# A fused image and text encoder: last sums for two tiles at once, the rank sums of a turn in another PSUM bank, and another order of steps

## The edit

Four things. (1) The last sums go by two tiles: GpSimd's addition, VectorE's three operations and the two semaphores between engines count pairs, and the load of a tile waits until the pair that used its buffer is summed. (2) The rank sums of all turns but the last go to c2, the image stage's third bank, instead of r1. Route's step 0 no longer waits for `slot_ready`; instead step 5 of route waits until c2's reader (`kdiag_ready` or `h_ready`) is done and until the slots of the turn before are, and image's step 5, the next to write c2, waits for `slot_ready`. (3) The table of times is another. (4) The 16-expert pieces in which weights are split into high and low parts were hung behind image steps 1, 3, 6 and 8; now they are four steps of the table.

```diff
-    image = {0: 0.00, 1: 1.68, 2: 2.60, 3: 4.15, 4: 4.68, 5: 5.04, "evT": 8.10, 6: 7.51, "embA": 9.13, "embB": 8.92, 7: 8.95, 8: 9.74, 9: 11.24}
-    attend = {0: 11.99, 1: 13.11, 2: 14.49, 3: 15.93, 4: 17.46, 5: 18.48, "5b": 19.63, 6: 21.25, 7: 21.44, 8: 22.26}
-    route = {0: 24.47, 1: 24.67, 2: 24.83, "2b": 27.20, 3: 27.75, 4: 28.72, 5: 32.59, 6: 33.53, 7: 40.55}
+    image = {0: 0.00, 1: 1.34, 2: 2.34, 3: 4.28, 4: 5.49, 5: 6.72, "evT": 7.34, 6: 7.52, "embA": 8.34, "embB": 9.00, 7: 8.42, 8: 9.97, 9: 10.45}
+    attend = {0: 11.59, 1: 12.69, 2: 13.58, 3: 16.11, 4: 17.07, 5: 17.78, "5b": 19.62, 6: 20.58, 7: 21.32, 8: 21.71}
+    route = {0: 23.54, 1: 24.24, 2: 25.53, "2b": 26.26, 3: 27.93, 4: 29.61, 5: 31.77, 6: 32.79, 7: 32.82}
+    weights = {0: 2.81, 1: 4.49, 2: 5.23, 3: 11.53}
...
+def passed(step, at):
+    return sum(s[:2] == step for s in ORDER[:ORDER.index(at)])
...
-        WEIGHT_STEPS = {("image", k, t): 4 * (t - 3) + j - 3 for t in range(3, TURNS) for j, k in enumerate((1, 3, 6, 8))
-                        if 0 <= 4 * (t - 3) + j - 3 < len(staged)}
+        def piece(step, turn):
+            i = 4 * (turn - 3) + step - 3
+            return i if 0 <= i < len(staged) else None
...
+        def counts_bank(turn):
+            return c2 if turn < TURNS - 1 else r1
...
# SyncE, load_tile(k)
-                at(sp, "sum_ready", k - SLOTS_T + 1)
+                at(sp, "sum_ready", (k - SLOTS_T) // 2 + 1)
...
# GpSimd
-            for k in range(TURNS * TILES):
-                pool.wait_ge(S[f"yt_in{k % SLOTS_T}"], 16 * TILE_LOADS[k])
-                last = yt[:, k % SLOTS_T, TOPK - 1, :]
-                pool.tensor_tensor(last, last, h2[:, k, :], ALU.add).then_inc(S["h2_added"], 1)
+            for k in range(0, TURNS * TILES, 2):
+                for j in range(2):
+                    pool.wait_ge(S[f"yt_in{(k + j) % SLOTS_T}"], 16 * TILE_LOADS[k + j])
+                last = yt[:, k % SLOTS_T:k % SLOTS_T + 2, TOPK - 1, :]
+                pool.tensor_tensor(last, last, h2[:, k:k + 2, :], ALU.add).then_inc(S["h2_added"], 1)
...
# ScalarE, store_tile(k)
-                act.wait_ge(S["sum_ready"], k + 1)
+                act.wait_ge(S["sum_ready"], k // 2 + 1)
...
# VectorE, route step 6
-                    own.link(v.tensor_tensor(slotv[:, :, :], r1[:, 0:TILES * E]...
+                    own.link(v.tensor_tensor(slotv[:, :, :], counts_bank(turn)[:, 0:TILES * E]...
...
# VectorE, add_up(k), now called for every second k
-                rows, o = yt[:, k % SLOTS_T, :, :], ot[:, k % SLOTS_T, :]
-                own.link(v.tensor_tensor(rows[:, 0:2, :], rows[:, 0:2, :], rows[:, 2:4, :], ALU.add))
-                own.link(v.tensor_tensor(o, rows[:, 0, :], rows[:, 1, :], ALU.add))
-                dve.wait_ge(S["bias_done"], 2 * (k // BT) + k % BT // 2 + 1)
-                b = bank[(k // 2) % 6]
-                v.tensor_tensor(o, o, b[:, k % 2 * D:(k % 2 + 1) * D], ALU.add).then_inc(S["sum_ready"], 1)
+                two = slice(k % SLOTS_T, k % SLOTS_T + 2)
+                rows, o = yt[:, two, :, :], ot[:, two, :]
+                own.link(v.tensor_tensor(rows[:, :, 0:2, :], rows[:, :, 0:2, :], rows[:, :, 2:4, :], ALU.add))
+                own.link(v.tensor_tensor(o, rows[:, :, 0, :], rows[:, :, 1, :], ALU.add))
+                dve.wait_ge(S["bias_done"], k // 2 + 1)
+                b = bank[(k // 2) % 6][:, 0:2 * D].rearrange("p (j d) -> p j d", j=2)
+                v.tensor_tensor(o, o, b, ALU.add).then_inc(S["sum_ready"], 1)
...
# TensorE, image step 5
                     pe.wait_ge(S["iprobT_act"], turn + 1)
+                    at(pe, "slot_ready", passed(("route", 5), ("image", 5, turn)))
...
# TensorE, route step 0
-                    at(pe, "slot_ready", turn)
...
# TensorE, route step 5
                     pe.wait_ge(S["keep_ready"], turn + 1)
+                    here = ("route", 5, turn)
+                    n = passed(("image", 1), here)
+                    if passed(("image", 7), here) < n:
+                        assert passed(("image", 5), here) < n
+                        pe.wait_ge(S["kdiag_ready"], 4 * n)
+                    else:
+                        pe.wait_ge(S["h_ready"], 3 * n)
+                    at(pe, "slot_ready", turn)
+                    counts = counts_bank(turn)
...
# and `counts` in place of r1 in its matmuls
```

More of the change, by code:

```diff
@@ L93, in order @@
 def order():
-    image = {0: 0.00, 1: 1.68, 2: 2.60, 3: 4.15, 4: 4.68, 5: 5.04, "evT": 8.10, 6: 7.51, "embA": 9.13, "embB": 8.92, 7: 8.95, 8: 9.74, 9: 11.24}
-    attend = {0: 11.99, 1: 13.11, 2: 14.49, 3: 15.93, 4: 17.46, 5: 18.48, "5b": 19.63, 6: 21.25, 7: 21.44, 8: 22.26}
-    route = {0: 24.47, 1: 24.67, 2: 24.83, "2b": 27.20, 3: 27.75, 4: 28.72, 5: 32.59, 6: 33.53, 7: 40.55}
+    image = {0: 0.00, 1: 1.34, 2: 2.34, 3: 4.28, 4: 5.49, 5: 6.72, "evT": 7.34, 6: 7.52, "embA": 8.34, "embB": 9.00, 7: 8.42, 8: 9.97, 9: 10.45}
+    attend = {0: 11.59, 1: 12.69, 2: 13.58, 3: 16.11, 4: 17.07, 5: 17.78, "5b": 19.62, 6: 20.58, 7: 21.32, 8: 21.71}
+    route = {0: 23.54, 1: 24.24, 2: 25.53, "2b": 26.26, 3: 27.93, 4: 29.61, 5: 31.77, 6: 32.79, 7: 32.82}
+    weights = {0: 2.81, 1: 4.49, 2: 5.23, 3: 11.53}
     steps = [(10 * t + at, stage, i, t) for t in range(TURNS)
-             for stage, ats in (("image", image), ("attend", attend), ("route", route)) for i, at in ats.items()]
+             for stage, ats in (("image", image), ("attend", attend), ("route", route), ("weights", weights)) for i, at in ats.items()]
     return [s[1:] for s in sorted(steps)]
 ORDER = order()
+def passed(step, at):
+    return sum(s[:2] == step for s in ORDER[:ORDER.index(at)])
 SHARED_LAST = 6
@@ L349, in run @@
             for stage_, step, turn in ORDER:
-                (image if stage_ == "image" else attend if stage_ == "attend" else route)(step, turn)
-                if weights and (stage_, step, turn) in WEIGHT_STEPS:
-                    weights(WEIGHT_STEPS[stage_, step, turn])
+                if stage_ != "weights":
+                    (image if stage_ == "image" else attend if stage_ == "attend" else route)(step, turn)
+                elif weights and piece(step, turn) is not None:
+                    weights(piece(step, turn))
+        def counts_bank(turn):
+            return c2 if turn < TURNS - 1 else r1
         def tile_of(turn, t):
@@ L1247, in route @@
                         dve.wait_ge(S[f"scattered{lane(turn - 2)}"], 16 * TILES * TOPK * nth(turn - 2))
-                    own.link(v.tensor_tensor(slotv[:, :, :], r1[:, 0:TILES * E].rearrange("p (t e) -> p t e", t=TILES),
+                    own.link(v.tensor_tensor(slotv[:, :, :], counts_bank(turn)[:, 0:TILES * E].rearrange("p (t e) -> p t e", t=TILES),
                                              kc[:, K_IOTA:K_VALID].unsqueeze(1).to_broadcast([P, TILES, E]), ALU.add))
@@ L1353, in add_up @@
             def add_up(k):
-                dve.wait_ge(S["h2_added"], k + 1)
+                dve.wait_ge(S["h2_added"], k // 2 + 1)
                 if k >= SLOTS_T:
-                    dve.wait_ge(S[f"out_stored{k % SLOTS_T}"], 16 * TILE_LOADS[k - SLOTS_T])
-                rows, o = yt[:, k % SLOTS_T, :, :], ot[:, k % SLOTS_T, :]
-                own.link(v.tensor_tensor(rows[:, 0:2, :], rows[:, 0:2, :], rows[:, 2:4, :], ALU.add))
-                own.link(v.tensor_tensor(o, rows[:, 0, :], rows[:, 1, :], ALU.add))
-                dve.wait_ge(S["bias_done"], 2 * (k // BT) + k % BT // 2 + 1)
-                b = bank[(k // 2) % 6]
-                v.tensor_tensor(o, o, b[:, k % 2 * D:(k % 2 + 1) * D], ALU.add).then_inc(S["sum_ready"], 1)
+                    for j in range(2):
+                        dve.wait_ge(S[f"out_stored{(k + j) % SLOTS_T}"], 16 * TILE_LOADS[k + j - SLOTS_T])
+                two = slice(k % SLOTS_T, k % SLOTS_T + 2)
[5 more added lines that the diff above has]
+                v.tensor_tensor(o, o, b, ALU.add).then_inc(S["sum_ready"], 1)
             split_low(0)
@@ L1377, in _ @@
                     add_up(k)
-            for k in range(EARLY_SUMS, TURNS * TILES):
+            for k in range(EARLY_SUMS, TURNS * TILES, 2):
                 add_up(k)
@@ L1569, in route @@
                     pe.wait_ge(S["keep_ready"], turn + 1)
+                    here = ("route", 5, turn)
[7 more added lines that the diff above has]
+                    counts = counts_bank(turn)
                     first = turn % GT == 0
-                    mm(r1[:, 0:TILES * E], tri_b[:, :], keep_b[:, :, :].rearrange("p t e -> p (t e)"), start=True, stop=False)
+                    mm(counts[:, 0:TILES * E], tri_b[:, :], keep_b[:, :, :].rearrange("p t e -> p (t e)"), start=True, stop=False)
                     for t in range(TILES - 1):
                         n = TILES - 1 - t
-                        ins = mm(r1[:, (t + 1) * E:TILES * E], ones_b[:, :], keep_b[:, t, :].unsqueeze(1).to_broadcast([P, n, E]),
```

(5 more changed lines are left out.)

## What the kernel has to compute

```python
h = tok(x, ...)                       # 32 images: 25 patches of 16x16 -> 192, attention with 12 heads of 16
t = expvals(quantum_params[x_txt])    # 32 x 128 tokens: a 6 qubit circuit in closed form, then @ post_w.T + post_b
h = concatenate([h, t], axis=1)       # 32 sequences of 153 rows of 192 numbers
h = h + attn(layernorm(h))            # 12 heads, key and value 64 wide (products of the weights are made once)
x2 = layernorm(h)
score = softmax(x2 @ gate_w + gate_b)             # 16 experts, in 8 groups of 2
keep  = top 4 of the experts in the top 4 groups
w     = 2.5 * score * keep
y     = sum_e w_e * ((silu(x2 Wu_e + bu_e) * (x2 Wg_e + bg_e)) Wd_e) + w @ bd
y    += (silu(x2 sWu + sbu) * (x2 sWg + sbg)) sWd + sbd
out   = h + y
```

## Where the time went without the edit

| | us |
|---|---|
| median of 3 runs | 770.58 (767.63 to 778.80) |
| the profiled execution | 769.32, span 767.5 |
| busy in the span: PE / PEld / DVE / POOL / ACT | 632.3 / 568.1 / 544.0 / 494.3 / 316.0 |
| granted TensorE clock, mean | 0.864 of full speed |
| the eight turns, to TensorE's last rank sum | 0 to about 412 |
| last turn's scatters, tables, first rows of an expert | about 412 to 464 |
| experts | about 464 to 700 |
| the last sums | about 700 to 767.5 |

### Its profile

One profiled execution on the slowest core, in us unless ns is written; L12 is line 12 of the kernel. 1 busy time (PEld: TensorE's weight loads), 2 busy tenths in 40 slices (PEclk: granted clock), 3 DMA queues, 4 the chain that ended last, 5 costly groups with the idle time before them and its releaser, 6 DMA issues. The chain is left out here.

```text
span 767.5 us, 18943 instructions
## 1 busy us (share of the span) xinstructions
PE 632.3 (82%) x5168; PEld 568.1 (74%) x5168; DVE 544.0 (71%) x2175; ACT 316.0 (41%) x790; POOL 494.3 (64%) x740
## 2 busy tenths in 40 slices
PE   2739899789898989896954799999999999999650
PEld 2727788578786869674844799999999999997440
DVE  1665286958595956856446578878887788888886
ACT  0204443434444342532211345656665666652000
POOL 7784999975554647172767754767776667773342
PEclk9767998979899977988675999999999999998555
DMA  6400010052433433231348745666666566658984
GB/s 178 121 8 23 1 57 1 1 188 103 160 134 131 163 119 133 81 120 59 117 164 249 238 154 155 198 182 194 189 186 189 176 179 193 187 185 255 311 279 142
DMA packets 71278, 113.28 MB, mean 148 GB/s; under 512 B 12208, under 2 KB 55128, under 8 KB 70904
## 3 DMA queue, kind: packets, MB, share of 16 engines
q1 hardware_dynamic: 48842, 67.60, 30.0%
q0 software_dynamic: 16768, 40.72, 14.6%
q10 hardware_dynamic: 5568, 3.76, 1.6%
HBM read 61.78 MB, written 51.65 MB: 148 GB/s over the span
## 5 line engine op out<-in xcount | busy, mean ns | idle before, releaser
L783 POOL DMA_INDIRECT xs<-rowbuf,slot_i x160 | 157.9, 987 | 117.0 <-DVE slot_i L1257 69.1
L807 POOL DMA_INDIRECT ytok<-ysb,yidx x168 | 161.5, 961 | 72.7 <-issue 45.7
L1319 DVE TENSOR_TENSOR hl_l<-bank,hl_h 128x256 fp32r<-128x256 f32 x208 | 77.5, 415 | 22.7 <-ACT hl_h L825 19.9
L825 ACT CAST hl_h<-bank 128x512 fp32r<-128x512 f32 x104 | 61.0, 587 | 46.2 <-PE bank L1386 39.9
L1386 PE MATMUL bank<-ident,xr 128*128 128x128 f32 x416 | 65.2, 281 | 10.8 <-DMA xr<-xs 6.6
L954 ACT ACTIVATE glu<-bank 128x256 f32<-128x256 f32 x104 | 40.1, 386 | 68.2 <-PE bank L1627 65.8
L1621 PE MATMUL bank<-wx,hl_h 128*128 (+1 forms) x208 | 68.0, 327 | 0.0
L1643 PE MATMUL bank<-wx,a_h 128*128 (+1 forms) x208 | 63.7, 306 | 0.5 <-DVE h L1339 0.5
L1325 DVE TENSOR_TENSOR act_t<-bank,glu 128x256 f32<-128x256 f32 x104 | 44.2, 425 | 27.2 <-ACT glu L954 26.4
L1625 PE MATMUL bank<-wx,hl_l 128*128 (+1 forms) x208 | 58.9, 283 | 3.5 <-DVE hl_l L1319 3.5
L1627 PE MATMUL bank<-wb,hl_l 66*128 (+1 forms) x208 | 59.6, 287 | 0.0
(11 more groups left out here) (387 smaller groups left out, 1852.1 us busy)
## 6 DMA issues: line engine op xcount, KB each, us to landing
xr<-xs SPq DMA_DIRECT2D x168, 144.0 KB
yt<-ytok SPq DMA_DIRECT2D x32, 384.0 KB
xd<-rowbuf SPq DMA_DIRECT2D x8, 640.0 KB, 3.4
xr<-xd SPq DMA_DIRECT2D x20, 256.0 KB
patch_sb<-in_patches_dram SPq DMA_DIRECT2D x8, 384.0 KB
out_dram<-ot ACTq DMA_DIRECT2D x32, 96.0 KB
ytok<-ysb,yidx POOLq DMA_INDIRECT x168
xs<-rowbuf,slot_i POOLq DMA_INDIRECT x160
```

The lines of the kernel that those rows point to most:

```text
L783: pool.indirect_dma_start(out=xs[turn // GT], in_=rowbuf[turn % 2][:, t, :], in_offset=None, out_offset=bass.IndirectOffsetOnAxis(ap=slot_ ...
L807: pool.indirect_dma_start(out=ytok, in_=ysb[:, n % SLOTS_Y, j, :], in_offset=None, out_offset=bass.IndirectOffsetOnAxis(ap=yidx[:, n % SLO ...
L825: nc.scalar.copy(dst, src).then_inc(S[name], 1)
L1319: v.tensor_tensor(hl_l[rows, q % 2, cols], XT[q % 2][rows, cols], hl_h[rows, q % 2, cols].bitcast(F32), ALU.subtract)\
```

## Timing with the edit

The kernel now needs 2.7% less time.

The changed kernel takes 747.71 us (median of 4 runs, 745.47 to 754.30) against 769.35 us: a ratio of 0.973, 95% interval 0.968 to 0.978. That is inside the forecast range, but 21.6 us faster where 9.5 less 1 had been counted. Medians here are of all executions of a kernel, while ratios and intervals leave out those more than 1.5% above its fastest.

A forecast was written before the change was run, and what follows sets the result against it. The prediction took TensorE to bound the turns and loads to pace the last sums. From 770.6 us it took 9.5 for half the wait and added 1 for the last sums: about 762 us, range 748 to 773.

The forecast's parts named there:

- What bounds the turns: In the turns: TensorE bounds the kernel, busy about 36 of every 40 us, idling mostly in one wait of 2.8 us.
- Half of the wait comes back: TensorE in the turns: some waiting returns at its next step needing VectorE, so half of 19 us is counted, 9.5 us.
- The bound itself: Route's step 0 in the turns: the gain is at most 2.8 us times seven turns with a predecessor, 19 us.
- The last turn: Route of the last turn: 6.66 us of waiting are VectorE's latency; only 1.94 us of transposes move under it.
- The last sums: End of the kernel: pairs save VectorE some 8 us, almost none on the path since loads set the pace; +1 us.
- a coarser ring of buffers: Last sums: a buffer stays taken until its pair is summed; counted within the +1 us.
- The other side: Turns and last sums: TensorE waits elsewhere, 2 us more a turn than saved, DMA idles; about 787 us; over 2% slower: 0.07.

## Review

### Why the prediction was right in its mechanism and too small in its size

**The main cause.** The gain comes from one wait: TensorE's transposes of a turn's rows stood behind VectorE's slots of the turn before, because the rank sums lay in a bank that the transposes write. With the rank sums moved to the other bank alone, in the old order and with single tiles in the last sums, the kernel took 744.7 us against 769.1 (ratio 0.970, interval 0.963 to 0.976). With the bank moved but the wait kept it took 769.3 (0.998, 0.994 to 1.003). The change as a whole took 747.7. In the profiled executions the gain has two parts: TensorE's idle time over seven turns fell from 47.9 to 29.6 us, and its busy time from 219.5 to 207.0 us, since the same matmuls ran at a higher granted clock.

**What bounds the turns: right.** The prediction read TensorE as the bound of the turns, busy 36 of 40 us, with most of its idle time in that one wait of 2.8 us a turn. With the wait gone a middle turn fell from 41.9 us (the mean of 41.03, 39.92 and 44.70; 40.3 in a second execution of the same turns) to 37.3.

**"Half of the wait comes back": wrong.** The forecast bounded the gain by 2.8 us times seven turns, 19 us, and counted half, expecting TensorE to be held at its next step that needs VectorE. In the changed kernel's trace no such wait appears. Before, TensorE waited 22.4 us for the slots in seven turns, 15.7 in the first six and 6.7 in the last. The six waits are gone whole; only the last turn's stays, under another name. All its idle time from the first turn's rank sums to the last's fell by 18.3 us. In the static order image and attend steps of later turns stand behind the transposes, so TensorE had work to go on with, and VectorE, busy about 30 us of a turn, had time to catch up; that this is why no wait came back is read from the busy times and wasn't tested.

**The bound itself: mis-sized, since it left the clock out.** The term was the length of the wait. But behind the pause the granted clock fell from full speed (2.4 GHz) to half, for about 4 us in one turn and about 17 us in another, while TensorE worked on at half speed. TensorE's busy time in the turns fell from 219.5 to 207.0 us with the same matmuls, 12.5 us, which adds to the 18.3 us of idle time. That size differs from execution to execution: a second one of the same turns, with only the last sums changed, had 216.7 us, and the changed kernel with the rank sums put back and the wait kept had 210.4. That the pause costs clock was shown by itself: the kernel before with sixteen useless transposes a turn laid into the pause, and the wait still there, took 759.8 us against 769.5 (0.986, 0.977 to 0.995), with the clock of three middle turns at 0.96 each instead of 0.92, 0.96 and 0.81. Its own matmuls took about 206 us there, an estimate from 220.6 us busy less 14.9 for the useless ones, as little as with the bank alone (206.4). Over the executions that the ratios compare the mean granted clock was 0.880 with the useless transposes against 0.867 of the kernel before run beside it, 0.882 with the bank alone against 0.872, and 0.867 against 0.867 with the bank moved and the wait kept. For the changed kernel it was 0.873, so how much of its own gain is clock rests on single profiled executions. The Trainium skill, TensorE: Matmul & The Clock Gate, section "What's actually happening", says that the throttled state is the default and that a hardware block sets the clock by how busy the array has been; the trace agrees in that stretches with 1.8 us of work in 4 us came just ahead of the two falls looked at in the kernel before.

**The last turn: wrong.** The prediction had 1.94 us of transposes moving under VectorE's latency there. They didn't: TensorE idled 6.66 us ahead of them before, for the slots, and 7.16 us after, for `rowbuf`, the normed rows themselves, which come no earlier. The stretch from the rank sums ahead of them to the last ones went from 23.42 to 23.96 us.

**The last sums: right that the saved work is off the path, the saving itself too small.** The forecast took 8 us off VectorE and gave the whole part +1 us. VectorE's busy time fell by 12.5 us (55.15 to 42.70) and the part went from 67.4 to 68.0 us. With the pairs alone the kernel took 772.4 us against 769.1, ratio 1.003 (0.999 to 1.007): VectorE waited for the loads and stores instead. The forecast had also named a coarser ring of buffers as a cost; the DMA engines were busy 0.85 and 0.87 of two stretches of the last sums where they had been 0.93 and 0.90, which fits it but wasn't isolated. The forecast's saving was too small because it counted undisturbed durations: the second operation of a tile, 0.35 us in the forecast, took 476 ns on average, and the pairs took 7.8 us off it (19.0 to 11.2), more than half of the whole. On the fixed share of an operation, the Trainium skill, VectorE: DVE Perf Modes, section on the TRN2 errata, gives (N+151)/0.96 ns for a float32 addition of N columns; the trace agrees, with 0.96 us at 768, 0.56 at 384 and, undisturbed, 0.36 at 192.

**The other side: it didn't come.** The forecast named a new order that makes TensorE wait at other steps. The changed kernel with the rank sums put back, so with new order, weights' steps and pairs alone, took 763.8 us against 769.1, ratio 0.997 (0.992 to 1.003). Its turns were even shorter in the profiled execution, 254.0 us from the first rank sums to the last against 267.3 and 264.0 in two executions of the old order, but its experts and last sums were longer.

**What stays open.** In the profiled executions the turns ended 28.7 us earlier but the whole span only 21.6 us, mostly since the experts, which the change doesn't touch, took 253.5 us instead of 247.7; TensorE's waits for its rows' loads were 9.8 us of them instead of 6.6. With the bank alone they took 248.6 us, with the useless transposes, in the old order, 251.1. Whether that is one execution or a cost of the rest of the change (the changed kernel's median is 3 us above that of the bank alone, with overlapping intervals) wasn't isolated; neither were the order and the weights' steps apart from each other.

### What to carry to other kernels

When TensorE bounds a stage and pauses once a turn, look at the granted clock behind the pause before you price it: here under 3 us of waiting cost 3 to 4.5 us a turn. A wait that comes from two uses of one buffer can be taken away by finding, in the static order of steps, another buffer whose own users leave a gap there; the order needn't change. And fewer, larger operations on an engine that waits for loads can save it time without saving the kernel any: here 12 us of VectorE's work turned into waiting.

### What the runs showed of the hardware

- A pause of TensorE of under 3 us (2.38 and 2.87 us ahead of the transposes) was followed by a fall of the granted clock from 1.00 to 0.50, and how long it stayed low differed between turns of one execution: it was back at 1.00 within 8 us in one and stayed low for some 17 us in another. So turns with the same instructions took 39.9 and 44.7 us.
- Useless work of TensorE made the kernel faster: 112 transposes more, 9.7 us less (769.5 to 759.8, ratio 0.986, interval 0.977 to 0.995).
- The clock's fall didn't vanish with the pause: without it, three middle turns still showed 0.91, where they had shown 0.92, 0.96 and 0.81, and with the useless transposes 0.96. In one of the changed kernel's turns the clock was 0.62 on average in a stretch of 4 us, down from 1.00, though TensorE had been busy 3.48 us of the 4 us ahead of it. What sets the remaining fall wasn't tried.
- VectorE's 192-wide additions from SBUF took 476 ns on average in the last sums, the 192-wide ones with an operand in PSUM 353 ns. In the timelines all 15 that start while GpSimd's addition for a later tile is running take 0.62 to 0.79 us, and the other 25 take 0.36; those with an operand in PSUM take 0.35 us either way. The Trainium skill, GPSIMD Engine Reference, says that the two engines share their SBUF interfaces, with contention where VectorE reads two SBUF inputs; the trace fits that. No run here took it apart.
